# A cross-attention megakernel: key and value projections of units 10 to 15 as three fp32r products, operands split on VectorE and GpSimd

## The diff under test

Units 10 to 15 (fills 40 to 63) are computed as three fp32r products in place of one fp32 product: context-high times weight-high, context-low times weight-high, context-high times weight-low. VectorE makes the high parts by copies into fp32r tiles, GpSimd the low parts of the weights by subtraction, VectorE the low part of the context. The split weights lie in rings of two units. Two of the fills move from the first wide phase to the second. Keys and values of the wide phases share 12 slots in place of 16, so units 12 to 15 reuse the slots of units 0 to 3, which gives room for the split tiles; the ring for the output weights goes from eight to seven. The loads of units 11 to 13 are issued ahead of the wait for the end of part 0's attentions, and no longer between the loads of query and output weights. GpSimd's add of a bias row to x now waits until the normalised rows are made.

```diff
 EARLY_UNITS = 8
+SLOTS = 12
+SPLIT_FROM, RING_W = 10, 2
 LAG1, TAIL1 = 3, 5
 
...
 FILLS = {
     "PE": [[2, 0, 1, 1, 0, 0, 0, 2, 0, 0, 1, 0, 1, 2, 1, 0, 0, 2, 2], [4, 0, 1, 1, 2, 0, 1, 2, 0, 0, 1, 0, 1, 2,
-        1, 4, 0, 1, 0, 0, 4], [1, 1, 1, 1, 1, 1, 1, 1, 1, 1, 1, 1, 1, 1, 0, 0, 0, 0, 0, 0, 0, 0, 4], [1, 1, 1,
-        1, 1, 1, 0, 0, 0, 0, 0, 0, 0, 0, 0, 0, 0, 0, 0, 0, 0, 0, 0]],
+        1, 4, 0, 1, 0, 0, 4], [1, 1, 1, 1, 1, 1, 1, 1, 1, 1, 1, 1, 0, 0, 0, 0, 0, 0, 0, 0, 0, 0, 4], [1, 1, 1,
+        1, 0, 0, 1, 1, 1, 1, 0, 0, 0, 0, 0, 0, 0, 0, 0, 0, 0, 0, 0]],
     "ACT": [[0, 0, 1, 0, 0, 0, 0, 0, 1, 0, 0, 1, 0, 1, 0, 1, 1, 0, 1, 2], [0, 0, 1, 0, 0, 1, 0, 0, 1, 0, 0, 1, 0,
-        1, 0, 1, 0, 3, 0, 0, 2], [1, 0, 1, 0, 1, 0, 1, 0, 1, 0, 1, 0, 1, 0, 0, 0, 0, 0, 0, 0, 0, 0, 2], [1, 0,
-        1, 0, 1, 0, 0, 0, 0, 0, 0, 0, 0, 0, 0, 0, 0, 0, 0, 0, 0, 0, 0]],
+        1, 0, 1, 0, 3, 0, 0, 2], [1, 0, 1, 0, 1, 0, 1, 0, 1, 0, 1, 0, 0, 0, 0, 0, 0, 0, 0, 0, 0, 0, 2], [1, 0,
+        1, 0, 0, 0, 1, 0, 1, 0, 0, 0, 0, 0, 0, 0, 0, 0, 0, 0, 0, 0, 0]],
     "DVE": [[0, 0, 0, 0, 1, 0, 0, 0, 0, 0, 1, 0, 1, 1, 0, 1, 0, 1], [1, 1, 0, 0, 1, 0, 0, 1, 0, 0, 1, 0, 2, 1, 1,
-        1, 1, 1, 0], [2, 0, 0, 1, 0, 1, 0, 1, 0, 1, 0, 1, 0, 1, 0, 1, 0, 0, 0, 0, 0, 0, 0, 0], [1, 1, 0, 0, 1,
-        0, 1, 0, 1, 0, 0, 0, 0, 0, 0, 0, 0, 0, 0, 0, 0, 0, 0, 0, 0]],
+        1, 1, 1, 0], [2, 0, 0, 1, 0, 1, 0, 1, 0, 1, 0, 1, 0, 1, 0, 0, 0, 0, 0, 0, 0, 0, 0, 0], [1, 1, 0, 0, 1,
+        0, 1, 0, 0, 0, 1, 0, 1, 0, 0, 0, 0, 0, 0, 0, 0, 0, 0, 0, 0]],
     "POOL": [[2, 0, 2], [5, 0, 1], [0, 2], [2, 0, 1], [0, 0, 0]]}
 MLP_PARTS = 4
 RING_KV, RING_VB = 8, 4
-RING_Q, RING_O = 8, 8
+RING_Q, RING_O = 8, 7
+
+SPLITS = {2: (12, 0), 3: (12, 1), 6: (13, 0), 7: (13, 1), 10: (14, 0), 11: (14, 1), 16: (15, 0), 17: (15, 1)}
+
+LOWS = ((0, 0, 0), (0, 0, 2), (0, 0), (3, 0, 1), (0, 0, 0))
...
@@ -141,8 +147,12 @@
         pt = [sb(f"pt{i}", [P, KT, P]) for i in range(2)]
         c1 = sb("c1", [P, 3, P])
         raw_q, raw_o = sb("raw_q", [P, RING_Q, 2 * D]), sb("raw_o", [P, RING_O, 2 * D])
-        keys.append(sb("keys1", [P, UNITS - EARLY_UNITS, 2, SP]))
-        vals.append(sb("vals1", [P, UNITS - EARLY_UNITS, KT, 2 * HD1]))
+        keys.append(sb("keys1", [P, SLOTS - EARLY_UNITS, 2, SP]))
+        vals.append(sb("vals1", [P, SLOTS - EARLY_UNITS, KT, 2 * HD1]))
+
+
+        encTh, encTl = sb("encTh", [P, KD, S], f32r), sb("encTl", [P, KD, S], f32r)
+        kv_h, kv_l = sb("kv_h", [P, RING_W, 4 * D], f32r), sb("kv_l", [P, RING_W, 4 * D], f32r)
...
         def unit_keys(u):
-            return keys[u // EARLY_UNITS][:, u % EARLY_UNITS, :, :]
+            slot = u % SLOTS
+            return keys[slot // EARLY_UNITS][:, slot % EARLY_UNITS, :, :]
 
         def unit_vals(u):
-            return vals[u // EARLY_UNITS][:, u % EARLY_UNITS, :, :]
+            slot = u % SLOTS
+            return vals[slot // EARLY_UNITS][:, slot % EARLY_UNITS, :, :]
+
+        def weights_of(u, c):
+
+            return slice(c * 2 * D, (c + 1) * 2 * D)
 
...
-            for u in range(6, 10):
+            for u in range(6, 13):
                 load_vb(u)
                 load_kv(u + 1)
             sp.wait_ge(x_new, 2)
             for v in range(3):
                 load_q(v)
-            load_o(0)
-            for u in range(10, 13):
-                load_vb(u)
-                load_kv(u + 1)
-                load_q(u - 7)
-                load_o(u - 9)
+            for v in range(3, 6):
+                load_o(v - 3)
+                load_q(v)
+            load_o(3)
             for v in range(6, PAIRS):
                 load_q(v)
                 load_o(v - 2)
...
             room, filled = places("POOL"), [0]
+            low_room, split = (n for part in LOWS for n in part), [SPLIT_FROM]
 
             def more():
+                for _ in range(next(low_room)):
+                    for c in range(2):
+                        split_lo(split[0], c)
+                    split[0] += 1
                 for _ in range(next(room)):
                     value_bias(filled[0] + 1)
                     filled[0] += 1
+
+            def split_lo(u, c):
+                at = weights_of(u, c)
+                pool.wait_ge(kv_hi, 2 * (u - SPLIT_FROM) + c + 1)
+                pool.tensor_tensor(kv_l[:, u % RING_W, at], raw_kv[:, u % RING_KV, at], kv_h[:, u % RING_W, at],
+                                   ALU.subtract).then_inc(kv_lo, 1)
 
             def layer_norm(c):
                 t = ln_tile(c)
@@ -352,6 +378,8 @@
                 else:
                     pool.wait_ge(d_rows, 16)
                     pool.wait_ge(x_new, r)
+
+                    pool.wait_ge(ln_xn, KT + r)
                 pool.tensor_tensor(x_bias[:, :], x_acc[:, 0, :], rows[:, r, :], ALU.add).then_inc(xb_new, 1)
 
...
                 act.wait_ge(f_mm, p + 1)
+                if u >= SLOTS:
+                    act.wait_ge(s_mm, 2 * (u - SLOTS) + 2)
                 act.activation(unit_keys(u)[:, r, 0:S], fill_bank(p)[:, 0:S], ACT.Identity,
...
+                if u >= SLOTS:
+                    dve.wait_ge(pv_mm, 2 * (u - SLOTS) + 2)
                 dve.tensor_tensor(unit_vals(u)[:, r, :], fill_bank(p)[:, 0:S], v_bias[:, u % RING_VB, :],
                                   ALU.add).then_inc(f_val, 1)
+
+            def split_hi(u, c):
+                at = weights_of(u, c)
+                dve.wait_ge(d_kv[u % RING_KV], 16 * (u // RING_KV + 1))
+                if u >= SPLIT_FROM + RING_W:
+                    dve.wait_ge(f_mm, 4 * (u - RING_W) + 4)
+                dve.tensor_copy(kv_h[:, u % RING_W, at], raw_kv[:, u % RING_KV, at]).then_inc(kv_hi, 1)
+
+            def split_encoder():
+                dve.tensor_copy(encTh[:, :, :], encT[:, :, :]).then_inc(enc_hi, 1)
+                dve.wait_ge(enc_hi, 1)
+                dve.tensor_tensor(encTl[:, :, :], encT[:, :, :], encTh[:, :, :], ALU.subtract).then_inc(enc_lo, 1)
...
-                    bias_keys(0)
...
-                    bias_keys(1)
+                    bias_keys(EARLY_UNITS, SLOTS - EARLY_UNITS)
...
             more()
+            for u in range(SPLIT_FROM, SPLIT_FROM + RING_W):
+                for c in range(2):
+                    split_hi(u, c)
+            split_encoder()
             add_out(2, m_down, 1)
...
                         query_out(gl + 2)
+                    if n < H1 and gl in SPLITS:
+                        split_hi(*SPLITS[gl])
+                    if gl == 2 * (UNITS - SLOTS):
+                        dve.wait_ge(s_mm, 2 * (UNITS - SLOTS))
+                        bias_keys(SLOTS, UNITS - SLOTS)
...
-                w, dst = raw_kv[:, u % RING_KV, :], fill_bank(p)[:, 0:S]
+                dst = fill_bank(p)[:, 0:S]
+                if u >= SPLIT_FROM:
+                    if p % 4 < 2:
+                        pe.wait_ge(kv_lo, 2 * (u - SPLIT_FROM) + p % 2 + 1)
+                    pe.wait_ge(enc_lo, 1)
+                    parts = ((encTh, kv_h), (encTl, kv_h), (encTh, kv_l))
+                    slot = u % RING_W
+                else:
+                    parts = ((encT, raw_kv),)
+                    slot = u % RING_KV
                 for k in range(KD):
-                    if p % 2 == 0:
-                        at = slice((r * KD + k) * HD1, (r * KD + k + 1) * HD1)
-                        last = pe.matmul(dst, w[:, at], encT[:, k, :], start=(k == 0), stop=(k == KD - 1))
-                    else:
-                        at = slice(2 * D + k * 2 * HD1, 2 * D + (k + 1) * 2 * HD1)
-                        last = pe.matmul(dst, encT[:, k, r * P:(r + 1) * P], w[:, at], start=(k == 0), stop=(k == KD - 1))
+                    for i, (enc, w) in enumerate(parts):
+                        start, stop = k == 0 and i == 0, k == KD - 1 and i == len(parts) - 1
+                        if p % 2 == 0:
+                            at = slice((r * KD + k) * HD1, (r * KD + k + 1) * HD1)
+                            last = pe.matmul(dst, w[:, slot, at], enc[:, k, :], start=start, stop=stop)
+                        else:
+                            at = slice(2 * D + k * 2 * HD1, 2 * D + (k + 1) * 2 * HD1)
+                            last = pe.matmul(dst, enc[:, k, r * P:(r + 1) * P], w[:, slot, at], start=start, stop=stop)
                 last.then_inc(f_mm, 1)
...
-                pe.wait_ge(kb, u // EARLY_UNITS + 1)
+                pe.wait_ge(kb, 1 + int(u >= EARLY_UNITS) + int(u >= SLOTS))
```

More of the change, by code:

```diff
@@ L69 @@
 RING_KV, RING_VB = 8, 4
-RING_Q, RING_O = 8, 8
+RING_Q, RING_O = 8, 7
+SPLITS = {2: (12, 0), 3: (12, 1), 6: (13, 0), 7: (13, 1), 10: (14, 0), 11: (14, 1), 16: (15, 0), 17: (15, 1)}
+LOWS = ((0, 0, 0), (0, 0, 2), (0, 0), (3, 0, 1), (0, 0, 0))
 def build(nc, x_in, enc_in, mask_self, mask_cross, consts, vec_in, row_in, w_qkv_in, w_ao_in, w_q_in, w_kv_in,
           w_co_in, w1_in, w2_in, wf1_in, wf2_in, kv_in, q_in, o_in, vb_in, out):
-    f32 = mybir.dt.float32
+    f32, f32r = mybir.dt.float32, mybir.dt.float32r
```

(8 more changed lines are left out.)

## What the kernel has to compute

```python
# part 0: 16 heads of 16: self-attention, cross-attention on the context, MLP with tanh-gelu (256 -> 1024 -> 256)
# part 1: two wide cross-attentions, 16 heads of 128 each, then an MLP with exact gelu
def _cross_attention(q_in, kv_in, wq, bq, wk, bk, wv, bv, wo, bo, bias_k, bias_v):
    b, q_len, _ = q_in.shape
    t = kv_in.shape[1]
    qh = (q_in @ wq + bq).reshape(b, q_len, H, K)
    kh = (kv_in @ wk + bk).reshape(b, t, H, K)          # K = 128
    vh = (kv_in @ wv + bv).reshape(b, t, H, K)
    kh = jnp.concatenate([kh, jnp.broadcast_to(bias_k, (b, 1, H, K))], axis=1)
    vh = jnp.concatenate([vh, jnp.broadcast_to(bias_v, (b, 1, H, K))], axis=1)
    logits = jnp.einsum('bqhk,bthk->bhqt', qh, kh) / jnp.sqrt(jnp.asarray(K, q_in.dtype))
    weights = jax.nn.softmax(logits, axis=-1)
    ctx = jnp.einsum('bhqt,bthk->bqhk', weights, vh).reshape(b, q_len, H * K)
    return ctx @ wo + bo

h = _layer_norm(x, ln1_scale, ln1_offset)
x = x + _cross_attention(h, xf_1, ...)
h = _layer_norm(x, ln2_scale, ln2_offset)
x = x + _cross_attention(h, xf_2, ...)
h = _layer_norm(x, ln_mlp_scale, ln_mlp_offset)
x = x + gelu(h @ w_fc1 + b_fc1) @ w_fc2 + b_fc2
```

## The kernel as it stood

| what | value |
|---|---|
| median time, 3 runs | 187.09 us (186.41 to 188.5) |
| the profiled execution, its own time | 188.05 us |
| its span, slowest core (7) | 186.3 us |
| spans of the cores | 184.0 to 186.3 us |
| mean granted TensorE clock, each core | 1.000 |
| busy: TensorE / VectorE / ScalarE / GpSimd | 95% / 47% / 52% / 12% |
| TensorE busy from 100 to 120, 140 to 160 us | 20.0 of 20 us each |
| fills: busy time of TensorE | 33.5 us (values, L826) + 33.4 us (keys, L823) |

### One profiled run, no edit

The page is one execution under the profiler, slowest core; times in us unless marked ns, Lnnn a source line. Parts: engine busy times, 40 slices in busy tenths (PEclk is TensorE's granted clock), DMA queues, the critical chain, the costliest instruction groups (busy, mean ns, idle before and its releaser), DMA issues.

```text
span 186.3 us, 3591 instructions; the slowest of 8 cores (184.0 to 186.3 us)
## 1 busy us (share of the span) xinstructions
PE 176.3 (95%) x1194; PEld 152.3 (82%) x1194; DVE 88.0 (47%) x288; ACT 97.0 (52%) x258; POOL 22.6 (12%) x46
## 2 busy tenths in 40 slices
PE   7898879999999999998999999999999999999794
PEld 7776558888787887976989999988898899988692
DVE  1546971243996136024673354450646664650400
ACT  3145796243699552623365564475335565676250
POOL 3301310015122003032101010000400000000300
PEclk9999999999999999999999999999999999999999
DMA  4899999989991007889997478258600088000000
GB/s 107 225 202 320 292 261 308 244 291 293 155 325 65 0 4 127 140 262 294 190 331 293 76 132 278 82 147 193 174 0 5 0 224 212 20 0 0 4 0 28
DMA packets 16194, 29.36 MB, mean 158 GB/s; under 512 B 1456, under 2 KB 7344, under 8 KB 16176
## 3 DMA queue, kind: packets, MB, share of 16 engines
q1 hardware_dynamic: 15888, 28.97, 57.7%
q10 hardware_dynamic: 288, 0.16, 0.4%
HBM read 29.00 MB, written 0.13 MB: 156 GB/s over the span
## 4 chain that ended last, share of the span: by engine, by line
PE 63%; DVE 4%; issue 2%; ACT 2%; POOL 1%; DVEq 0%; ACTq 0%; POOLq 0%
PE bank L826 10%; PE bank L823 9%; PE quad L1022 8%; PE quad L1035 7%; PE bank L1069 7%; PE bank L1057 6%; PE quad L999 4%; PE bank L1007 4%; PE quad L1044 4%; DVE tm L662 1%; PE bank L908 1%; PE quad L1057 1%; PE bank L893 1%; DVE x_acc L616 1%; POOL rstd L346 1%
## 5 line engine op out<-in xcount | busy, mean ns | idle before, releaser
L826 PE MATMUL bank<-raw_kv,encT 128*128 128x256 f32 x128 | 33.5, 384 | 0.8 <-DVE vals L610 0.8
L823 PE MATMUL bank<-encT,raw_kv 128*128 128x256 f32 x128 | 33.4, 383 | 0.9 <-DMA raw_kv<-in_kv 0.9
L426 ACT ACTIVATE keys<-bank,vec 128x256 f32<-128x256 f32 x32 | 15.2, 474 | 24.4 <-PE bank L823 24.4
L826 PEld LDWEIGHTS bank<-raw_kv,encT 128*128 128x128 f32 x128 | 22.8, 190 | 5.0 <-DVE vals L610 1.6
L823 PEld LDWEIGHTS bank<-encT,raw_kv 128*128 128x128 f32 x128 | 22.7, 190 | 4.9 <-issue 2.3
L725 DVE TENSOR_REDUCE nm<-quad 128x1 f32<-128x257 f32 x32 | 13.6, 425 | 26.3 <-PE quad L1035 26.2
L534 ACT ACTIVATE pt<-quad 128x256 f32<-128x256 f32 x32 | 12.3, 385 | 20.0 <-PE quad L1044 20.0
L610 DVE TENSOR_TENSOR vals<-bank,v_bias 128x256 f32<-128x256 f32 x32 | 13.3, 415 | 17.5 <-PE bank L826 14.8
L1022 PE MATMUL quad<-hT,raw_q 128*128 128x128 f32 x128 | 19.6, 276 | 0.0
L1069 PE MATMUL bank<-raw_o,c 128*128 128x256 f32 x64 | 19.3, 384 | 0.0
L540 ACT ACTIVATE pr<-quad,nm 128x257 f32<-128x257 f32 x32 | 15.1, 473 | 7.8 <-DVE nm L725 7.8
(11 more groups left out here) (92 smaller groups left out, 240.6 us busy)
## 6 DMA issues: line engine op xcount, KB each, us to landing
raw_kv<-in_kv SPq DMA_DIRECT2D x16, 512.0 KB, 12.0
raw_vb<-in_vb SPq DMA_DIRECT2D x16, 256.0 KB, 12.2
raw_q<-in_q SPq DMA_DIRECT2D x16, 256.0 KB, 6.1
raw_o<-in_o SPq DMA_DIRECT2D x16, 256.0 KB, 6.3
w_up<-in_w SPq DMA_DIRECT2D x1, 1024.0 KB, 16.5
w_down<-in_w SPq DMA_DIRECT2D x1, 1024.0 KB, 21.0
w_up<-in_wf SPq DMA_DIRECT2D x4, 256.0 KB, 3.8
w_down<-in_wf SPq DMA_DIRECT2D x4, 256.0 KB, 4.5
```

The costliest lines, as they stand in the source:

```text
L426: act.activation(unit_keys(u)[:, r, 0:S], fill_bank(p)[:, 0:S], ACT.Identity, bias=col("bk", 2 * u + r), scale=1.0).then_inc(f_key, 1)
L823: last = pe.matmul(dst, w[:, at], encT[:, k, :], start=(k == 0), stop=(k == KD - 1))
L826: last = pe.matmul(dst, encT[:, k, r * P:(r + 1) * P], w[:, at], start=(k == 0), stop=(k == KD - 1))
```

## On the chip

Faster: a run takes 1.1% less time than it did.

The changed kernel takes 185.07 us (median of 14 runs, 184.11 to 186.22); the kernel before takes 187.15 us beside it. The ratio is 0.989, with a 95% interval of 0.985 to 0.992. The forecast was 181.9 us.

The account below looks back on a forecast made before the run. TensorE was taken to bound the kernel where the change acts, almost without a gap through both wide attention phases. Sum: 187.1 - 5.0 (products) - 0.8 (bias row) + 0.6 (lost cover) = 181.9 us, range 180.0 to 186.0.

Parts of the forecast that it names:

- products of 24 fills: Units 10 to 15, wide phases: six products give 0.66 us a fill, 0.21 less than now; -5.0 us on the path.
- bias row behind the norm row: Phase starts, where TensorE waits for xn: about -0.4 us at the last, perhaps as much at the first.
- cover lost by shorter fills: Some 0.3 us of waiting before the norm's turn at 133.97, some 0.3 more where single fills covered evictions.
- An fp32r product at about the price of a 128-column fp32 instruction, its weight load hidden: TensorE's fills: 256 fp32r columns assumed to make a single sweep, costing what 128 fp32 columns cost, 0.11 us with weight load.
- The added work on half-idle engines: VectorE's copies and GpSimd's subtractions: charged nothing, as both engines are half idle and transposes trail scores by three heads.
- this very collision for xn: GpSimd's add at 132.73 ran beside VectorE's xn at 132.83; xn took 0.78 us, same-size pn 0.37 on average.
- The moved fills: Wide phases: the prediction counted units 10 to 15 as 24 fills, all in these phases, with no term for their places.
- The loads issued sooner: The earlier loads were claimed to fall into idle DMA time, with no cost in the sum.

## Afterwards

### Why the prediction was wrong

The time went from 187.15 to 185.07 us, faster as forecast, but by 2.1 us and not by 5.2. The main cause of the gain is the cheaper projection: three fp32r products take 0.71 us a fill (a fill is one block of key or value projections that TensorE does between the steps of a head) where one fp32 product took 0.865, 3.7 us over 24 fills if each saves its full share. The main cause of the shortfall of some 3.1 us is that 2.0 us came back, nearly all of it near the starts of the wide phases and through VectorE, which the forecast had priced at nothing; the other 1.3 us is that the product was dearer than forecast. The stages between TensorE's transposes of the normalised rows, the same on nearly all cores to 0.1 us, give this account (minus is time won; the last column is what the runs showed):

| term | forecast | measured | by |
|---|---|---|---|
| products of 24 fills | -5.0 | -3.7 | 24 x 0.155; a head with a fill: 2.84 us before, 2.68 to 2.69 after |
| bias row behind the norm row | -0.8 | -0.87 | undone alone: stages 0.39, 0.20 and 0.28 us longer |
| GpSimd's subtractions stretch pn on VectorE | 0 | +1.04 | left out alone: stages 0.35 to 0.37 and 0.69 us shorter |
| gap in the fills of the second phase | 0 | +0.99 | closed (with the splits left out): 42.43 to 41.44 us |
| cover lost by shorter fills | +0.6 | +0.55 | a remainder, what is left of the stages' sum of -1.99; not tried alone |

**An fp32r product at about the price of a 128-column fp32 instruction, its weight load hidden: right in kind.** A product of 256 columns as fp32r starts every 0.12 us, where a 128-column fp32 instruction takes 0.11, and TensorE stays without gaps from fill to scores. The Trainium skill says in "FP8 and Floating Point Precision", section "TensorE Precision Notes", that true fp32 is four passes through the array and that the reduced form truncates to about 22 bits. An estimate from that section, if fp32r is this reduced form and one such product is one pass: three of them do three quarters of the passes. 0.71 of 0.865 us is 0.82, so the trace agrees in kind and is somewhat dearer.

**Its size: the first step that missed.** The forecast took 0.11 us, the share of one of four 128-column fp32 instructions in 0.45 us, rounded down. The fp32r product takes 0.118 us, and six of them 0.71 and not 0.66 us. A saving is a small difference of two large numbers here: 7% on a product took a quarter off the saving, 1.3 us in all.

**The added work on half-idle engines, charged at nothing: the step that failed.** The forecast charged nothing for VectorE's copies and GpSimd's subtractions, since both engines are half idle and transposes trail the scores by three heads. VectorE's share of the span was 47% before and GpSimd's 12%, but these are averages, and the trailing does not protect: by the code the transposes of head n also wait for the query of head n+4, which VectorE makes behind pn. At the start of a wide phase a head has no context and output products yet, so TensorE asks for the next query every 0.9 to 1.6 us in place of 2.7, and VectorE's row maximum, value eviction, pn (the scaled probabilities) and query are then the path. There the subtractions of GpSimd ran beside pn. pn took 0.66 to 1.06 us in place of 0.35. With the subtractions of units 12 to 15 alone left out, VectorE's copies still in place, the two wide phases took 44.48 and 42.43 us in place of 44.85 and 43.12, the length that they have with copies and subtractions both left out: the extra work of VectorE was indeed free, and that of GpSimd, an engine that TensorE never waited for there, cost 1.04 us. The forecast had named this very collision for xn, counted its removal as a gain, and did not ask where the new GpSimd work would make it again. The Trainium skill, "SBUF — State Buffer", section "Terms", calls the pair of ports between these two engines an exclusive lock, held for the whole instruction, the loser fully blocked. The trace agrees: pn at 137.00, issued while a subtraction ran, ends at 137.85, 0.15 us behind the end of that subtraction at 137.70, and so do the other three at the phase starts, 0.14 to 0.15 us behind theirs.

**The moved fills: not seen at all.** Two fills went from the first wide phase to the second, and the forecast counted fills and not their places. The eight fills of the second phase stand at places 1 to 4 and 7 to 10 of the table, with a gap between, because by the code unit 15 cannot be split before unit 13 has been multiplied: the split weights lie in a ring of two units. Heads 2 and 3, counted from 0, thus have no fill, just where the first transposes meet the query of head 4. TensorE waited 1.33 us there. Without the splits 0.6 us of the wait stayed, and with the gap closed as well it was gone and the phase 0.99 us shorter: a fill at head 3 is free there, since that head takes 1.93 to 1.94 us with it or without it, while the same fill at a later head costs 0.70 to 0.71. Whether the gap costs the same with the splits in place was not tried; the fifth fill would then stand closer to the split of unit 15, which it needs.

**GpSimd's add of the bias row moved behind xn, forecast at 0.8 us: right in cause and size.** xn fell from 0.80 to 0.41 us at the three norms from the first wide phase on, and with the early add put back alone the three stages were 0.39, 0.20 and 0.28 us longer, 0.87 together. Only at the last norm is TensorE's wait one for xn (1.2 to 0.8 us). Ahead of the first wide phase it is one for the value eviction, which stands behind xn in VectorE's order (0.8 to 0.4 us).

**Cover lost by shorter fills, forecast at 0.6 us: near in size, but shown as a remainder only.** The trace shows two of its places. Head 3 of the first wide phase, with a fill, went from 1.96 to 1.94 us and not down by 0.155. From the last scores of that phase to the turn of the next norm it went from 10.33 to 9.83 us, 0.50 less, where four shorter fills and the bias row would have given 0.8.

**The loads issued sooner, forecast at nothing: no cost seen.** The stage ahead of the first wide phase had its old 12.77 us again once the early bias row alone was put back, with the loads still sooner and the splits of units 10 and 11 in it. The loads were not tried alone.

**Cheaper products pay in full only where TensorE is the limit.** With all splits in place, going back to fp32 products cost only 2.5 of the 3.7 us, since the longer fills hid waits on VectorE. The three effects are not independent, and the table adds them in one order; another order would shift some tenths between its rows.

### What to carry to other kernels

Work handed to an idle engine is priced by what it blocks, not by that engine's share of the span: look at each place where it would run, and which instruction of the neighbour on the path would run beside it. A gain per fill is only worth its full size where the faster engine is still the limit; in this kernel it stopped being so first at the phase starts, with their short steps. When a change moves fillers to make room for their preparation, look at what stood at the places they left.

### What the runs showed of the hardware

- GpSimd's tensor-tensor instructions stretched two kinds of VectorE scalings that read and write SBUF only (pn 0.35 to 0.66, 0.85 and 1.06 us; xn 0.41 to 0.80 us). VectorE instructions that read PSUM were not slowed there: the row maximum from 136.28 took 0.41 us and the value eviction from 136.68 took 0.40 us, both beside the subtraction from 136.44 to 137.70.
- VectorE's copy of 128 x 512 from f32 to fp32r took 0.42 us in the wide phases, GpSimd's subtraction of the same size 1.28 us.
- An fp32r product of 256 columns with its weight load took 0.118 us; the fp32 product of the same size 0.43 us, 3.7 times as long.
